# Layer norms of a fused transformer kernel: the constant is added to the variance on GpSimd instead of VectorE

**Profiler page.** The page is one execution under the profiler, slowest core; times in us unless marked ns, Lnnn a source line. Parts: engine busy times, 40 slices in busy tenths (PEclk is TensorE's granted clock), DMA queues, the critical chain, the costliest instruction groups (busy, mean ns, idle before and its releaser), DMA issues.

```text
span 681.3 us, 13005 instructions
## 1 busy us (share of the span) xinstructions
PE 573.9 (84%) x4715; PEld 471.3 (69%) x4715; DVE 436.7 (64%) x1330; ACT 248.2 (36%) x472; POOL 312.8 (46%) x313
## 2 busy tenths in 40 slices
PE   6988786569978888889899778899999999999881
PEld 5767654568978787778895766576667766667650
DVE  4589788953434333343334876778888788887793
ACT  3143254003322222222333144344444444445754
POOL 4765203876667666566552243322342223423431
PEclk9999898769999999999999979699999999999997
DMA  8980001227767677776617900000100010000001
GB/s 293 413 321 17 25 23 29 53 65 238 261 197 247 221 223 216 229 239 212 222 66 266 374 1 1 7 8 6 32 12 4 15 27 4 15 17 1 1 0 62
DMA packets 29568, 79.45 MB, mean 117 GB/s; under 512 B 7104, under 2 KB 12096, under 8 KB 29264
## 3 DMA queue, kind: packets, MB, share of 16 engines
q1 hardware_dynamic: 23088, 65.66, 27.4%
q0 software_dynamic: 6432, 13.16, 6.9%
HBM read 62.57 MB, written 16.25 MB: 116 GB/s over the span
## 4 chain that ended last, share of the span: by engine, by line
PE 56%; DVE 27%; issue 8%; ACT 3%; another core or an unknown queue 3%; POOL 1%; DMA 0%; DVEq 0%; ACTq 0%; SPq 0%; POOLq 0%
PE bank L814 12%; PE bank L1002 8%; PE bank L990 8%; PE bank L824 7%; DVE stats L267 3%; DVE arena L306 2%; DVE arena L1778 2%; PE bank L966 2%; PE bank L893 2%; DVE hidden L1864 2%; ACT hidden L1249 2%; PE bank L573 2%; DVE mv L271 1%; PE bank L808 1%
## 5 line engine op out<-in xcount | busy, mean ns | idle before, releaser
L282 POOL TENSOR_TENSOR rstd<-veps,minus_half 128x4 f32<-128x4 f32 x52 | 54.0, 1038 | 227.4 <-DVE veps L275 221.7
L814 PE MATMUL bank<-hidden,ring 128*128 128x160 f32 x768 | 117.8, 304 | 2.6 <-DVE hidden L1852 2.5
L1864 DVE TENSOR_TENSOR hidden<-bank,hidden 128x480 f32<-128x480 f32 x64 | 41.9, 655 | 111.9 <-ACT hidden L1249 64.2
L814 PEld LDWEIGHTS bank<-hidden,ring 128*128 128x128 f32 x768 | 108.9, 194 | 2.9 <-DVE hidden L1852 2.9
L1482 POOL DMA_INDIRECT returned_rows<-x1t,scatter_all x80 | 79.8, 997 | 55.4 <-PE bank L814 25.8
L824 PE MATMUL bank<-hidden,ring 128*128 128x160 f32 x384 | 66.0, 308 | 27.5 <-DVE hidden L1864 22.4
L824 PEld LDWEIGHTS bank<-hidden,ring 128*128 128x128 f32 x384 | 55.7, 192 | 33.7 <-DVE hidden L1864 26.9
L1249 ACT ACTIVATE hidden<-bank 128x480 f32<-128x480 f32 x64 | 37.3, 582 | 105.7 <-PE bank L814 67.3
L1475 POOL DMA_INDIRECT arena<-dispatch_rows,gather_all x50 | 53.2, 1064 | 33.4 <-DVE scatter_all L1810 14.1
L1314 ACT ACTIVATE arena<-bank,layer_cols 128x512 f32<-128x512 f32 x64 | 43.9, 688 | 60.4 <-PE bank L990 60.4
L1002 PE MATMUL bank<-ring,arena 128*128 128x128 f32 x512 | 60.0, 275 | 1.4 <-issue 1.4
(11 more groups left out here) (234 smaller groups left out, 1074.9 us busy)
## 6 DMA issues: line engine op xcount, KB each, us to landing
ring<-in_ew SPq DMA_DIRECT2D x64, 576.0 KB
returned_rows<-zeros SPq DMA_DIRECT2D x16, 512.0 KB, 15.4
arena<-returned_rows SPq DMA_DIRECT2D x6, 512.0 KB, 13.8
hidden<-returned_rows SPq DMA_DIRECT2D x4, 512.0 KB
ring<-returned_rows SPq DMA_DIRECT2D x4, 512.0 KB
ring<-in_l1w SPq DMA_DIRECT2D x8, 256.0 KB, 2.7
returned_rows<-x1t,scatter_all POOLq DMA_INDIRECT x80
shared<-in_xr SPq DMA_DIRECT2D x1, 1024.0 KB, 8.3
```

Of the source, the lines that this page charges most:

```text
L282: pool.tensor_tensor(rstd[:, s, :], veps[:, s, :], minus_half[:], ALU.pow).then_inc(sem(f"rstd{which}_ready"), 1)
L814: mm = pe.matmul(bank[2 * (n % 2) + part][:, CAP * f:CAP * f + CAP], ring[:, n % RING, P * (FB * part + f):P * (FB * part + f) + P], E["xt ...
L1864: v.tensor_tensor(E["prod"][:, n % 2, :], bank[2 * (n % 2)][:, 0:FB * CAP], E["silu"][:, n % 2, :], ALU.mult).then_inc(sem("prod_g_ready"), 1)
```

**Timings so far.**

| | before |
|---|---|
| time, median of 3 | 681.6 us (681.17 to 682.77) |
| profiled execution, its own time | 683.09 us |
| span of the profiled execution | 681.3 us |
| granted TensorE clock, mean | 0.958 of full speed |
| busy: PE, VectorE (DVE), ScalarE (ACT), GpSimd (POOL) | 573.9, 436.7, 248.2, 312.8 us |
| chain that ended last, by engine | PE 56%, DVE 27%, issue 8%, ACT 3%, POOL 1% |
| experts stage, about | up to 372 us |
| encoder layers and tail, about | 372 to 681 us |

**Reference program.**

```python
x = layernorm(x + causal_linear_attention(x))            # norm "first"
x = layernorm(x + mixture_of_64_experts_top8(x))         # norm "combine"
e = sqrt(128) * x + sinusoidal_positions
for i in range(4):                                       # 16 heads of 8, hidden width 512
    e = e + linear_attention(layernorm(e, ln1)) @ Wo + bo    # norm "norm1"
    e = e + relu(layernorm(e, ln2) @ W1 + b1) @ W2 + b2      # norm "norm2"
x = layernorm(x + layernorm(e, lnf))                     # norms "final", then "second"
x = layernorm(x + gelu_block_on_the_chosen_75_percent(x))    # norm "last"

def layernorm(x):
    m, v = mean(x), var(x)
    return (x - m) / sqrt(v + 1e-5)
```

**Modification.** VectorE no longer adds the constant. Where the negated mean is needed, that operation signals GpSimd; elsewhere the last `bn_aggr` does. GpSimd waits for the signal, adds the constant into the same small tile, waits for its own result, and takes the power as before. In the "final" norm VectorE waits for the signal of its own `bn_aggr` before it reads the mean. GpSimd gets a counter of its own for these waits.

```diff
@@ norm_stats, norm_rstd @@
             ch.after(k)
             v.sem_inc(sem("steps"))
-            for i in range(GT):
-                k = ch.did(v.bn_aggr(mv[:, s, i, :], stats[:, s, i, :]))
-            ch.after(k)
+            var_ready = sem(f"var{NORMS[kind][0]}_ready")
             if shifted or kind in ("first", "second", "last"):
-                v.tensor_scalar(neg_mean[:, s, :], mv[:, s, :, 0], -1.0, None, ALU.mult)
-            v.tensor_scalar(veps[:, s, :], mv[:, s, :, 1], EPS_LN, None, ALU.add).then_inc(
-                sem(f"var{NORMS[kind][0]}_ready"), 1)
+                for i in range(GT):
+                    k = ch.did(v.bn_aggr(mv[:, s, i, :], stats[:, s, i, :]))
+                ch.after(k)
+                v.tensor_scalar(neg_mean[:, s, :], mv[:, s, :, 0], -1.0, None, ALU.mult).then_inc(var_ready, 1)
+            else:
+                for i in range(GT):
+                    ins = v.bn_aggr(mv[:, s, i, :], stats[:, s, i, :])
+                ins.then_inc(var_ready, 1)
+
+        pool_steps = Chain(None, sem("pool_step"))
 
         def norm_rstd(pool, kind, n, g):
             which, before = NORMS[kind]
             s = 2 * which + g % 2
             pool.wait_ge(sem(f"var{which}_ready"), before + n + 1)
+            pool.sem_inc(sem("steps"))
+            pool_steps.after(pool_steps.did(pool.tensor_scalar(veps[:, s, :], mv[:, s, :, 1], EPS_LN, None, ALU.add)))
             pool.tensor_tensor(rstd[:, s, :], veps[:, s, :], minus_half[:], ALU.pow).then_inc(
                 sem(f"rstd{which}_ready"), 1)
@@ scale_final @@
                 b = 2 * NORMS["final"][0] + g % 2
+                v.wait_ge(sem("var0_ready"), NORMS["final"][1] + g + 1)
@@ VectorE's counted steps in a loop body @@
-            steps = GROUPS * (2 * 2 * GT + 1 + 3)
+            steps = GROUPS * (2 * GT + 1 + 3)
```

More of the change, by code:

```diff
@@ L1429, in _ @@
             pool.memset(minus_one[:], -1.0).then_inc(sem("minus_one_ready"), 1)
-            pool.memset(new_token[:], 1.0).then_inc(sem("pool_consts"), 1)
-            pool.memset(minus_half[:], -0.5).then_inc(sem("pool_consts"), 1)
-            pool.wait_ge(sem("pool_consts"), 2)
+            pool_steps.eng = pool
+            pool_steps.did(pool.memset(new_token[:], 1.0))
+            pool_steps.after(pool_steps.did(pool.memset(minus_half[:], -0.5)))
             pool.memset(new_token[:].rearrange("p (i e) -> p i e", e=NE)[:, :, 0:1], 0.0).then_inc(
@@ L1591, in _, with body @@
             pool.wait_ge(sem("rows_in"), 16)
-            pipeline(pool, fill, slot, tail)
+            def body(l):
+                if l is None:
+                    pool_steps.end_loop(LAYERS - 1)
+                else:
+                    pool_steps.loop(l - 1, 2 * GROUPS)
+            pipeline(pool, fill, slot, tail, body)
         @block.vector
```

**Forecast.** In most slots TensorE was taken to wait on a VectorE stretch ending with the norm2 apply, with GpSimd's power the gate after the change. Slots 0.4 + fill 0.8 - tail 0.3 = +0.9 us: 682.5 us, range 680.7 to 684.0.

**Effect.** New time over old: 1.0064, so slower.

The changed kernel takes 685.2 us (median of 33 runs, 680.4 to 689.4), against 680.7 us for the kernel before in the same comparison (33 runs, 677.2 to 683.5): a ratio of 1.0064, 95% interval 1.0048 to 1.0081. It is slower by about 4.4 us. The prediction set out from 681.6 us and added 0.9 us, with a range from -0.9 to +2.4 us (680.7 to 684.0 us).

The account below looks back on a forecast made before the run.

Parts of the forecast that it names:

- the tail: At the end, VectorE's chain sheds four small additions, about 0.5 us; the last power starts 0.2 us later: 0.3 us gained.
- the slots: In 13 pipelined attention-and-MLP slots the norm2 apply starts 0.03 us later a slot, 0.4 us lost in all.
- The stall on VectorE goes, and GpSimd becomes the gate at the same place.: Before the norm2 apply, VectorE's 0.90 us addition goes, readying it up to 0.7 us sooner, but the apply awaits GpSimd's power.
- 0.38 us of slack: In the slot shown, from the norm2 power's end at 496.64 to the apply's start at 497.02.
- The fill loses 0.8 us, 0.2 us for each of four powers.: While the pipeline fills, powers stand on the chain of waits four times, each about 0.2 us later: 0.8 us in all.

**Why the prediction was wrong.**

The main cause is that GpSimd's addition lies in series with the power, in every norm, while what it replaced on VectorE was cheaper on that path. With the addition alone left out the kernel took 673.6 us, 0.99 of the kernel before; with it 685.2 us; with a second one 689.7 us. One slot took 13.71, 14.33 and 14.70 us in these three, and 14.24 us before the change. The steps that failed are the tail, which was to gain and lost, and the slots, whose loss was sized at a third: together they were put at +0.1 us and measured +2.0 us, which alone takes the forecast of +0.9 us beyond the +2.4 us at which its range ended.

- *The stall on VectorE goes, and GpSimd becomes the gate at the same place.* Right. A slot with no addition on either engine took 13.71 us; above that, VectorE's two additions, one of them stalled, had cost 0.53 us and GpSimd's two cost 0.62 us. The net is +0.09 us. At 13.71 us TensorE is the limit, so neither figure is the whole delay that the additions cause on their own path. On that stall, the Trainium skill, "SBUF — State Buffer", section "Terms", says that VectorE and GpSimd share a pair of ports which one holds for a whole instruction while the other stands still; the trace before agrees, as VectorE's 128x4 addition lasted 0.90 us, until GpSimd's 1.26 us addition was over, against 0.17 us elsewhere.
- *The apply comes 0.03 us later a slot, 0.4 us in 13.* The term was too small: 0.09 us, 1.2 us in 13. The forecast delayed the norm2 power by 0.4 us (0.3 us of its own and 0.1 us from norm1) against 0.38 us of slack. The path from the norm1 aggregates to the end of the norm2 power grew from 6.36 to 6.79 us, by 0.43 us, so this total was nearly right, but by luck. The norm1 handoff was put too low: 0.22 us and not 0.1 us (0.29 to 0.51 us from aggregates to power). 0.12 us of it is the separate semaphore instruction between GpSimd's wait and its first operation, which the diff shows and the prediction did not price: without it, the handoff fell from 0.20 to 0.08 us. The norm2 part was put too high: from the end of the large addition to the power it took 0.11 us before and 0.28 us after, 0.17 us more and not 0.3 us. What is left of the miss is the 0.04 us from the end of the power to the start of the apply (499.74 to 499.78), which was counted as slack: 0.43 + 0.04 - 0.38 = 0.09 us.
- *The tail gains 0.3 us, as VectorE's chain sheds its additions.* The sign was wrong: from the power after 11 slots to the last power it lost 1.0 us, of which 0.2 us belongs to the last two slots. The same stretch took 65.93 us with the addition left out, 66.64 us before, 67.63 us in the changed kernel and 68.42 us with two additions. The step took VectorE for the tail's only limit (its chain shows five such additions there, 0.54 us in all, and not four). The power was hardly behind VectorE there, and delaying it made it the limit: the apply of the "final" norm waited for the power at no time before, and 3 times, 2.2 us in all, after. Timeline before, then after, of the last "final" norm:

```profile
651.12 1.04 POOL L282 TENSOR_TENSOR rstd<-veps,minus_half 128x4 f32<-128x4 f32 x1 [5.25 <-DVE veps L275]
652.22 1.14 DVE L2067 SCALAR_TENSOR_TENSOR arena<-arena,rstd,x 128x128 f32<-128x128 f32 x4
```

```profile
655.35 1.04 POOL L289 TENSOR_TENSOR rstd<-veps,minus_half 128x4 f32<-128x4 f32 x1
656.42 1.14 DVE L2082 SCALAR_TENSOR_TENSOR arena<-arena,rstd,x 128x128 f32<-128x128 f32 x4 [0.46 <-POOL rstd L289]
```

  Before, the power ended at 652.16 us, when VectorE was ready anyway; after, VectorE stands for 0.46 us. It then stands another 0.48 us before the next statistics (657.56 to 658.04 us); it does so too in the kernel without GpSimd's addition, so that wait is not the addition's, and its cause is open. At the very end the last negated mean to the last power grew from 0.38 us (670.77 to 671.15) to 0.67 us (675.12 to 675.79).
- *The fill loses 0.8 us, 0.2 us for each of four powers.* The price of a power was about right, where it can be read: from the end of the aggregates to the apply, the first "combine" norm grew from 1.74 to 1.97 us, the first norm1 from 1.71 to 1.97 us, and the first norm2 from 1.33 to 1.58 us, 0.23 to 0.26 us each. The two traces differ by 1.97 us over the fill, but single traces cannot settle how much of this is the change's. Two kernels without GpSimd's addition, which differ by the semaphore instruction alone, took 66.74 and 70.03 us over the same stretch, at a granted clock of 0.92 and 0.85. In the first combine and norm1 GpSimd's addition took 0.46 us, not 0.23 us. The Trainium skill, "GPSIMD Engine Reference", section "Specifications", says that GpSimd contends for its interface to SBUF with VectorE instructions of two SBUF inputs; the 0.46 us beside such VectorE additions (1.12 us for two, both operands in SBUF) agrees. It is not what makes the fill longer, though: the power beside the same VectorE additions had taken 1.34 and 1.39 us before and took 1.19 us after, so addition and power together were longer by 0.40 and 0.35 us, hardly more than the 0.33 us of a slot.

The windows of the fill, from the statistics of the first "combine" norm to the norm1 power of the first slot, before and after:

```profile
378.12:447.87 69.75, 56.81 (x496) 46.15 (x497) 51.46 (x185) 24.07 (x46) 23.11 (x25) 0.88 0.20 75
```

```profile
378.79:450.51 71.72, 57.91 (x497) 46.68 (x498) 50.17 (x174) 24.25 (x46) 25.90 (x37) 0.88 0.19 73
```

The same without GpSimd's addition, and then without the semaphore instruction too:

```profile
378.21:444.95 66.74, 53.58 (x496) 44.23 (x497) 49.91 (x174) 23.87 (x46) 23.08 (x25) 0.92 0.21 79
```

```profile
377.06:447.09 70.03, 57.60 (x496) 47.62 (x497) 49.67 (x174) 23.79 (x46) 23.00 (x26) 0.85 0.21 79
```

Each line has the window, its length, the busy us of PE, its weight loads, VectorE, ScalarE and GpSimd, then the granted clock, DMA share, GB/s.

- *Nothing was said of the first stage.* The four norms ahead of the experts were left out of the sum. In the traces the statistics right behind the experts start 0.67 us later. What came up on the way goes along with TensorE's clock: the third of these powers came at 78.64 us before and at 80.75 us after, with a granted clock of 0.94 and 0.89 between 60 and 90 us; but the kernels without the addition and with two, which have the same VectorE change there, had it at 79.31 and 78.05 us, with 0.94 and 1.00. With two additions the statistics behind the experts started at 374.88 us, 3.9 us sooner than with one. How much of the 4.4 us belongs to this stage stays open.

So the slots, the tail and the end account for 2.0 us of the 4.4 us (1.01 + 0.95). Where the other 2.4 us arise is not shown. With norm1 and norm2 put back alone, the kernel still took 682.5 us, 1.0016 to 1.0074 of the kernel before, though its slots were as before and its tail only 0.27 us longer; so some of the loss lies in the first stage or the fill, but no run sets these two apart.

**What to carry to other kernels.**

Price a move of a small operation by the latency of the path that it stands on, not by the busy time of the engine that it leaves: here VectorE lost 14.5 us of work, and the kernel became 0.6% slower. Count for the receiving engine the operation, the wait on its own result and every separate semaphore instruction (0.23 + 0.08 + 0.12 us here), and multiply by the times that the path passes through it in one period, which was two (a second addition of 0.19 us lengthened the slot by 0.37 us). An engine that isn't the limit but ends within a few tenths of a microsecond of it becomes the limit when it is given more.

**What the runs showed of the hardware.**

- A GpSimd operation on 128x4 elements cost 0.23 us, and the power behind it began 0.31 us after it did; beside large VectorE additions with both operands in SBUF it cost 0.46 us.
- One semaphore instruction of its own between a GpSimd wait and the next operation cost 0.12 us (0.20 against 0.08 us).
- Taking the two 128x4 additions of a slot off VectorE, one of which stood 0.90 us beside GpSimd's large addition, with nothing put in their place, was worth 0.53 us a slot (14.24 to 13.71 us); TensorE was then the limit.
